# Slots, load order and buffer ring of two projections, and a preloaded last residual quarter, in a two-layer transformer kernel

**Trace summary.** One profiled execution on the slowest core, in us unless ns is written; L12 is line 12 of the kernel. 1 busy time (PEld: TensorE's weight loads), 2 busy tenths in 40 slices (PEclk: granted clock), 3 DMA queues, 4 the chain that ended last, 5 costly groups with the idle time before them and its releaser, 6 DMA issues.

```text
span 4903.9 us, 68904 instructions; the slowest of 8 cores (4879.8 to 4903.9 us)
## 1 busy us (share of the span) xinstructions
PE 4653.3 (95%) x24912; PEld 2304.4 (47%) x24912; DVE 1403.6 (29%) x3790; ACT 1118.6 (23%) x1823; POOL 321.3 (7%) x433
## 2 busy tenths in 40 slices
PE   7899999989999999999999886999999999999996
PEld 5566666654445444444444332444444444444442
DVE  4555555561116443433333111010011011001101
ACT  5555555550004211111111111000100110010001
POOL 0000000002211000000000222000000000001001
PEclk9999999999999999999999998999999999999998
DMA  5433333343346633334332645443563465347434
GB/s 169 106 91 98 91 98 91 89 111 101 103 107 192 144 76 78 67 67 82 76 74 61 172 131 147 152 172 130 200 202 135 157 216 178 128 181 218 160 124 143
DMA packets 215529, 627.46 MB, mean 128 GB/s; under 512 B 20320, under 2 KB 130048, under 8 KB 189984
## 3 DMA queue, kind: packets, MB, share of 16 engines
q1 hardware_dynamic: 181152, 481.36, 29.3%
q0 software_dynamic: 33472, 133.31, 14.6%
q10 hardware_dynamic: 576, 8.39, 0.5%
HBM read 588.40 MB, written 127.93 MB: 146 GB/s over the span
## 4 chain that ended last, share of the span: by engine, by line
PE 86%; DMA 9%; DVE 2%; issue 2%; ACT 1%; SPq 0%; POOL 0%; DVEq 0%; ACTq 0%; POOLq 0%
PE p_big L1133 15%; PE p_big L1346 12%; PE p_big L730 9%; PE p_m L1133 7%; PE p_big L1364 6%; PE p_m L1346 6%; DMA s_p<-FR 5%; PE p_big L719 4%; PE p_m L1364 3%; PE p_tr L1346 3%; PE p_st L1346 3%; PE p_big L823 2%; PE p_big L759 2%; PE p_big L812 2%; PE p_st L1364 2%; PE p_tr L1364 2%
## 5 line engine op out<-in xcount | busy, mean ns | idle before, releaser
L1133 PE MATMUL p_big<-Z,WS 128*128 128x512 bf16 x3424 | 748.3, 379 | 0.0
L1346 PE MATMUL p_big<-XB,WG 128*128 128x512 bf16 x2816 | 617.5, 380 | 23.8 <-DVE FR L1279 23.8
L730 PE MATMUL p_big<-XN,WQK 128*128 128x512 bf16 x2048 | 512.5, 379 | 20.5 <-ACT QT L890 19.1
L1133 PEld LDWEIGHTS p_big<-Z,WS 128*128 128x128 bf16 x3424 | 334.9, 98 | 403.0
L922 ACT ACTIVATE EB<-p_big,CEXPB 128x512 bf16<-128x512 f32 (+3 forms) x640 | 398.7, 624 | 393.3 <-PE p_big L759 389.5
L1346 PEld LDWEIGHTS p_big<-XB,WG 128*128 128x128 bf16 x2816 | 276.1, 98 | 358.2 <-issue 27.7
L1133 PE MATMUL p_m<-Z,WS 128*128 128x512 bf16 x1696 | 374.7, 379 | 0.0
L1379 ACT ACTIVATE SG<-p_big 128x512 bf16<-128x512 f32 x176 | 105.1, 597 | 1038.8 <-PE p_big L1346 1038.8
L1346 PE MATMUL p_m<-XB,WG 128*128 128x512 bf16 x1408 | 311.1, 379 | 0.0
L1364 PE MATMUL p_big<-WD,HQ 128*128 128x512 bf16 x1408 | 305.2, 379 | 0.0
L1412 DVE SCALAR_TENSOR_TENSOR HQ<-p_m,SG 128x512 bf16<-128x512 f32 x88 | 60.9, 692 | 836.3 <-PE p_m L1346 836.3
(11 more groups left out here) (200 smaller groups left out, 4844.9 us busy)
## 6 DMA issues: line engine op xcount, KB each, us to landing
WG<-s_wgu SPq DMA_DIRECT2D x86, 2048.0 KB, 8.1
WD<-s_wdn SPq DMA_DIRECT2D x64, 1408.0 KB, 7.1
s_wgu<-dqB_out SPq DMA_DIRECT2D x168, 256.0 KB, 2.3
WS<-ws POOLq DMA_DIRECT2D x80, 512.0 KB, 7.1
s_wdn<-dqE_out SPq DMA_DIRECT2D x88, 256.0 KB, 3.5
XT<-x SPq DMA_DIRECT2D x16, 1024.0 KB, 13.4
WQK<-wqk POOLq DMA_DIRECT2D x16, 1024.0 KB, 9.2
WS<-cw POOLq DMA_DIRECT2D x32, 512.0 KB, 10.2
```

Of the source, the lines that this page charges most:

```text
L730: i = t.matmul(bank, WQK[a % 2][:, m * 256 + o:m * 256 + o + 128], XN0[:, m * T + b * 512:m * T + (b + 1) * 512], start=(m == 0), stop=(m ...
L1133: i = t.matmul(BK[f % 6], WS[slot_e(e)][:, c * 128:(c + 1) * 128], Z[:, c * T + o:c * T + o + 512], start=(c == 0), stop=(c == NCH - 1))
L1346: i = t.matmul(BK[4 * up + n], WG[li % 3][:, c * 512 + n * 128:c * 512 + (n + 1) * 128], XB[tq % 2][:, c * 512:(c + 1) * 512], start=(c == ...
```

**Old kernel.**

| what | value |
|---|---|
| time, median of 3 runs | 4925.81 us (4908.83 to 5549.38) |
| time of the profiled execution | 4905.4 us, span 4903.9 us |
| spans of the eight cores | 4879.8 to 4903.9 us |
| PE busy | 4653.3 us, 95% of the span, mean granted clock 0.984 |
| PE, base and attention-out projection, 1080 to 1550 us | busy 434.77 of 470 us, granted clock 0.90, 0.96, 0.95, 0.97 in four stretches |
| scan's matmuls end, last stage's begin | 2719.4 us, 3032.0 us |
| granted clock 2703-2760, 2760-2860, 2860-2980, 2980-3030 us | 0.94, 0.97, 0.97, 0.74 |
| `OBR` load, issued at 2720.39 us | 24.23 us |
| 16 matmuls of one 512-column tile at full clock | 3.45 us |
| after the down projection's last matmul: VectorE's block operation | 0.76 us each, 16 in all, the last begun at 4894.2 us |

**Computes.**

```python
x = L0_attn_x                                   # [8, 2048, 2048]
# layer 0
xn = layernorm(x)
x = x + attention(xn, w_project, w_out)         # 16 heads of 128, causal softmax
      + (xn @ base_w.T + base_b + 2.0 * lora)   # top-2 of 8 experts of rank 16
# layer 1
xn = layernorm(x)
n = xn * rms_w / sqrt(mean(xn^2) + 1e-5)
a = sigmoid(n @ A_w.T + A_b); u = sigmoid(n @ D_w.T) * (n @ B_w.T)
c = silu(n @ Ca_w.T) * (n @ Cb_w.T)
h[t] = a[t] * h[t-1] + u[t]                     # scan along the 2048 tokens
scan = (c * h) @ out_w.T + out_b + xn
y = (silu(xn @ gate.T) * (xn @ up.T)) @ down.T  # 4-bit weights, inner width 5632
x = x + scan + y / sqrt(mean(y^2) + 1e-6)
```

**Patch.**

- Out projection of attention: 14 weight slots instead of 10. `CSLOT` maps the 32 pieces to slots. The four new slots lie where the router's tiles were and are used once these are read, so pieces 10 to 13 load during block 0. The first group has six tiles instead of four (base 0 to 5, then `wo` 0 to 5). The three buffers `XF` of block 3 are taken in another order, so that tile 0 doesn't go to the memory that the stores of block 2 are read from.
- Scan's out projection: loads go four tiles ahead instead of five, so that with six buffers a load waits for the store two tiles back. The first 512 columns of the bias row have a buffer of their own (`OBR0`), loaded during the scan stage. The remaining 1536 are waited for only at block 1.
- Last stage: the first matmuls of gate/up wait for their own PSUM bank's evacuation instead of all 64. The 16 `s_p1` blocks of the last quarter go to 16 buffers (`P1T`) of their own, loaded while the down projection runs. The square roots of the last quarter come as each tile is finished, VectorE's blocks behind them, and SyncE's queue does these 16 stores.

The diff, without places where only an index is renamed (`n % NWS` to `CSLOT[n]`, `XF[tt % 3]` to `XF[(tt + 1) % 3]`):

```diff
--- before.py
+++ after.py
@@ -366,12 +366,13 @@
 NWS = 10
+CSLOT = list(range(14)) + [0, 1] + list(range(2, 10)) + [0, 1, 2, 3, 4, 5, 10, 11]
 SCAN = 16 * 20
...
 def slot_e(e):
-    return (4 + e) % NWS
+    return e % NWS
@@ -461,20 +462,21 @@
 
-    WS = [at(f"WS{i}", [128, 2048], BF16, offset=R2 + 4096 * i) for i in range(NWS)]
+    WS = [at(f"WS{i}", [128, 2048], BF16, offset=o) for i, o in enumerate(
+        [R2 + 4096 * i for i in range(NWS)] + [R2 + 41088] + [R2 + 49280 + 4096 * i for i in range(3)])]
     RA = at("RA", [128, NCH * RAW], BF16, offset=R2 + 41088)
...
     MGT = at("MGT", [128, T], BF16, offset=R2 + 41088)
-    ZB = at("ZB", [128, D], BF16, offset=R2 + 41088)
+    ZB = at("ZB", [128, D], BF16, offset=R2 + 32768)
     MIDG = at("MIDG", [128, T], BF16, offset=R2 + 45184)
-    XB1 = [at(f"XB1{i}", [128, D], BF16, offset=R2 + 49280 + 4096 * i) for i in range(2)]
+    XB1 = [at(f"XB1{i}", [128, D], BF16, offset=R2 + (36864, 53376)[i]) for i in range(2)]
     BAL = at("BAL", [ER, 3 * 512], BF16, offset=R2 + 62592)
...
     BB = at("BB", [128, 512], F32, offset=DQO + 8192)
-    XF = [at(f"XF{i}", [128, D], F32, offset=o) for i, o in enumerate((DQO, R2 + 8192, R2 + 57472))]
+    XF = [at(f"XF{i}", [128, D], F32, offset=o) for i, o in enumerate((DQO, R2 + 24576, R2 + 57472))]
@@ -483,13 +485,15 @@
     FR = [at(f"FR{i}", [128, 512], F32, offset=DQO + 2048 * i) for i in range(6)]
-    OBR = at("OBR", [128, D], F32, offset=R0 + 48 * KB1)
+    OBR0 = at("OBR0", [128, 512], F32, offset=R2 + 63616)
+    OBR = at("OBR", [128, 3 * 512], F32, offset=R0 + 48 * KB1)
 
     XB = [at(f"XB{i}", [128, GUT], BF16, offset=R0 + 16 * KB1 * i) for i in range(2)]
-    WG = [at(f"WG{i}", [128, GUT], BF16, offset=o) for i, o in enumerate((R0 + 32 * KB1, R2, R2 + 16384))]
+    WG = [at(f"WG{i}", [128, GUT], BF16, offset=o) for i, o in enumerate((R0 + 32 * KB1, R2 + 24576, R2))]
     WD = [at(f"WD{i}", [128, DNT], BF16, offset=o) for i, o in enumerate((R1 + 44 * KB1, R0 + 48 * KB1))]
     HQ = at("HQ", [128, NGC * 512], BF16, offset=R1)
-    P1 = [at(f"P1{i}", [128, 512], F32, offset=R2 + 32768 + 2048 * i) for i in range(4)]
+    P1 = [at(f"P1{i}", [128, 512], F32, offset=R2 + 16384 + 2048 * i) for i in range(4)]
+    P1T = [at(f"P1T{i}", [128, 512], F32, offset=R2 + (24576 if i < 8 else -16384) + 2048 * i) for i in range(16)]
     YF = at("YF", [128, 4 * D], F32, offset=R2 + 41088)
@@ -561,18 +565,23 @@
             g.wait_ge(kb.sem("pj"), NI)
+        elif n < 14:
+            g.wait_ge(kb.sem("mtr"), 2)
+            g.wait_ge(kb.sem("mgt"), 1)
         else:
-            g.wait_ge(kb.sem("cwd"), n - NWS + 1)
-        CWV[n] = kb.inc(g.dma_start(out=WS[n % NWS][:], in_=ins["cw"][ob, part, :, q * 2048:(q + 1) * 2048]),
-                        f"wld_{n % NWS}", 16)
+            g.wait_ge(kb.sem("cwd"), max(m for m in range(n) if CSLOT[m] == CSLOT[n]) + 1)
+        CWV[n] = kb.inc(g.dma_start(out=WS[CSLOT[n]][:], in_=ins["cw"][ob, part, :, q * 2048:(q + 1) * 2048]),
+                        f"wld_{CSLOT[n]}", 16)
 
     def e_load(g, e):
-        if e < 8:
+        if e < 6:
             g.wait_ge(kb.sem("cwd"), 25 + e)
+        elif e < 8:
+            g.wait_ge(kb.sem("xn"), NT)
+            g.wait_ge(kb.sem("zn"), 2 * NT)
+            g.wait_ge(kb.sem("x1t_1"), 16 * 6)
         elif e < 10:
-            g.wait_ge(kb.sem("xn"), 14)
-            g.wait_ge(kb.sem("zn"), 28)
-            g.wait_ge(kb.sem("x1t_1"), 16 * 5)
+            g.wait_ge(kb.sem("ltx" if e == 9 else "ltz"), 30 if e == 9 else 32)
         elif e < 90:
@@ -626,17 +635,15 @@
             for tt in range(NT):
-                if ob > 0 and tt == (4 if ob < 3 else 0):
-                    for n in range(8 * ob + 6, 8 * ob + NWS):
-                        if n < 32:
-                            c_load(g, n)
+                if tt == 4 and ob < 3:
+                    for n in ((10, 11, 12, 13), (18, 19, 20, 21), (24, 25, 30, 31))[ob]:
+                        c_load(g, n)
                 add(ob, tt)
                 if ob == 3 and tt in (14, 15):
-                    for e in range(4 * (tt - 14), 4 * (tt - 14) + 4):
+                    for e in range(0, 4) if tt == 14 else range(4, 6):
                         e_load(g, e)
-            if ob < 3:
-                for n in range(8 * ob + NWS, 8 * ob + NWS + 4):
-                    c_load(g, n)
+            for n in ((14, 15, 16, 17), (22, 23), (26, 27, 28, 29), ())[ob]:
+                c_load(g, n)
@@ -649,16 +656,19 @@
         def load_tile(tt):
-            s = tt % 3
+            s = (tt + 1) % 3
             if tt >= 3:
...
                 sync.wait_ge(kb.sem(f"x1t_{s}"), 16 * (tt // 3))
-            elif tt == 0:
+            elif tt == 2:
                 for i in range(4):
...
                 sync.wait_ge(kb.sem("cwd"), 24)
+                sync.wait_ge(kb.sem("cf"), 48)
+            if tt < 12:
+                sync.wait_ge(kb.sem(f"x1s_{tt % 4}"), 16 * (8 + tt // 4 + 1))
             kb.inc(sync.dma_start(out=XF[s][:, 0:1536], in_=x1d[tt * 128:(tt + 1) * 128, 0:1536]), f"xtl_{s}", 16)
@@ -681,7 +691,8 @@
             sync.wait_ge(kb.sem("cst"), 48 + tt + 1)
-            kb.inc(sync.dma_start(out=rows(x1d, tt, 3), in_=XF[tt % 3][:, 1536:2048]), f"x1t_{tt % 3}", 16)
+            kb.inc(sync.dma_start(out=rows(x1d, tt, 3), in_=XF[(tt + 1) % 3][:, 1536:2048]),
+                   f"x1t_{(tt + 1) % 3}", 16)
             if tt % 4 == 1 and tt > 4:
@@ -798,7 +809,8 @@
                     t.wait_ge(kb.sem("oev"), 16 * NH)
-                    t.wait_ge(kb.sem("mdg"), 2)
+                    if k >= 6:
+                        t.wait_ge(kb.sem("mdg"), 2)
             elif k < 48:
@@ -836,8 +848,8 @@
                 item_mm(ii, m)
-        base(0, 2)
-        base(0, 3)
+        for tt in range(2, 6):
+            base(0, tt)
         t.wait_ge(kb.sem("mgt"), 1)
@@ -847,11 +859,11 @@
         for ob in range(3):
-            for gr in range(4):
-                for tt in range(4 * gr, 4 * gr + 4):
-                    if ob > 0 or gr > 0:
+            for a, b in ((0, 6), (6, 10), (10, 14), (14, 16)) if ob == 0 else ((0, 4), (4, 8), (8, 12), (12, 16)):
+                for tt in range(a, b):
+                    if ob > 0 or tt >= 6:
                         base(ob, tt)
-                for tt in range(4 * gr, 4 * gr + 4):
+                for tt in range(a, b):
                     wo(ob, tt)
@@ -1099,17 +1111,24 @@
     dq.place("E", DQO)
+    X1T = [kb.n(f"x1t_{i}") for i in range(3)]
 
...
     def _(g):
-        for e in range(8, 90):
+        for e in range(6, 90):
             e_load(g, e)
+            if e == 12:
+                g.wait_ge(kb.sem("xn"), NT)
+                g.wait_ge(kb.sem("zn"), 2 * NT)
+                for i in range(3):
+                    g.wait_ge(kb.sem(f"x1t_{i}"), X1T[i])
+                kb.inc(g.dma_start(out=OBR0[:], in_=row_all("out_b", 0, 512)), "obl0", 16)
 
...
         sync.wait_ge(kb.sem("zn"), 2 * NT)
-        sync.wait_ge(kb.sem("x1t_0"), 16 * 6)
+        sync.wait_ge(kb.sem("x1t_0"), 16 * 5)
         dq.pump_sync(sync, 48)
@@ -1202,15 +1221,18 @@
         g.wait_ge(kb.sem("ef"), SCAN)
-        kb.inc(g.dma_start(out=OBR[:], in_=row_all("out_b", 0, D)), "obl", 16)
-        g.wait_ge(kb.sem("obl"), 16)
+        kb.inc(g.dma_start(out=OBR[:], in_=row_all("out_b", 512, 3 * 512)), "obl", 16)
+        g.wait_ge(kb.sem("obl0"), 16)
         for kk in range(64):
...
             g.wait_ge(kb.sem("fa"), kk + 1)
-            kb.inc(g.tensor_tensor(FR[kk % 6][:], FR[kk % 6][:], OBR[:, ob * 512:(ob + 1) * 512], AL.add), "fb", 1)
+            if kk == 16:
+                g.wait_ge(kb.sem("obl"), 16)
+            row = OBR0[:] if ob == 0 else OBR[:, (ob - 1) * 512:ob * 512]
+            kb.inc(g.tensor_tensor(FR[kk % 6][:], FR[kk % 6][:], row, AL.add), "fb", 1)
@@ -1224,11 +1246,11 @@
 
-        for kk in range(5):
+        for kk in range(4):
             load(kk)
         for kk in range(64):
-            if kk + 5 < 64:
-                load(kk + 5)
+            if kk + 4 < 64:
+                load(kk + 4)
             sync.wait_ge(kb.sem("fev"), kk + 1)
@@ -1302,6 +1324,11 @@
                        f"wdl_{di % 2}", 16)
+        for o in range(48, 64):
+            ti, dg = o // 4 % 4, o % 4
+            sync.wait_ge(kb.sem("ov"), o + 1)
+            kb.inc(sync.dma_start(out=rows(out, 12 + ti, dg), in_=YF[:, ti * D + dg * 512:ti * D + (dg + 1) * 512]),
+                   "osl", 16)
@@ -1315,7 +1342,7 @@
             load(o)
-        for o in range(64):
+        for o in range(48):
             tq, ti, dg = o // 16, o // 4 % 4, o % 4
@@ -1323,8 +1350,12 @@
                    f"os_{ti}", 16)
-            if o + 4 < 64:
+            if o + 4 < 48:
                 load(o + 4)
+        for j in range(16):
+            if j % 8 == 0:
+                g.wait_ge(kb.sem("p6g" if j else "p6u"), 176 if j else 172)
```

(56 more changed lines are left out.)

**Forecast.** PE was taken to bound the kernel except at three places; gains of 86 + 31 + 26 = 143 us off 4905.4 to 4925.8 us gave 4762 to 4783, taken as 4772 us, range 4742 to 4812 us.

**Outcome.** The edit saved 3.3% of the run time.

| | before | after |
|---|---|---|
| profiled execution | 4905.4 us | 4745.85 us |
| spans of the eight cores | 4879.8 to 4903.9 us | 4736.3 to 4744.3 us |
| PE busy | 4653.3 us | 4621.8 us |
| mean granted clock, slowest core | 0.984 | 0.997 |
| median of 6 runs each, same chip | 5155.59 us | 5107.61 us |

Both medians contain executions in which the cores of one die, or of both, ran at a lower clock and took longer, so the change is read from the others, 4908.83, 4921.16 and 4925.81 us before and 4745.85 and 4756.16 us after. Their ratio is 0.9673, with a 95% interval from 0.9642 to 0.9705, which is 3.3% faster. On 4925.81 us that is 4765 us (4750 to 4781).

What follows compares the result with a forecast made beforehand.

Steps and rivals of the forecast that it cites:

- The step on the out projection: Scan's out projection: the load waiting for the store two tiles back overlaps both; 5 of 91 us excess stay, 86 us gained.
- The strongest argument for the other side: Scan's out projection: overlapping stores and loads grow, memory traffic holds it; only some 60 us left, 4855 us; within 2%: 0.05.
- The step on the bias row: Scan's out projection: the first tile waits for a 24.23 us bias load; counted within the 86 us gain.
- The step that failed by its size: Attention's out projection: fourteen slots and two more base tiles ahead cover nearly all 22.5 us of weight waits; 26 us gained.
- The step on the tail: End of last stage: last quarter preloaded, roots and twelve blocks mostly under the last matmuls, some 14 us remain; 31 us gained.
- The step on the scan stage: Scan stage: no PE idle time in the stage itself, so it keeps its length.

**Why the main mechanism was right and the sum too small.**

**The main cause.** Over half of the gain comes from the scan's out projection, where a queue waited for its own newest store. SyncE's queue held, for each tile, a load and a store in program order. With six buffers and loads five tiles ahead, the load needed the buffer of the store issued one step earlier, so the queue stood still for that store's whole flight. Along the chain of waits a flight took 4.19 us in the mean and, but for the first one (2.40 us), 3.34 us at the least. With 0.32 us of issue and small gaps that is 3.8 us or more, and exceeds TensorE's 3.45 us a tile. Loads four tiles ahead wait for a store one tile older. The stage fell from 305.9 to 221.0 us at the median core, and 64 tiles of 3.45 us are 221. Three runs show it: this edit alone, put into the kernel before, brought the stage to 231.2 us and the kernel from about 4910 to 4826 us; taken out of the changed kernel, it raised the stage to 278.8 us and the kernel from 4746 to 4825 us; and with five tiles ahead but a seventh buffer the stage was 221.0 us on every core. The Trainium skill's page "DMA: Bandwidth & Descriptors", section "Anatomy of one DMA — SWDGE (gpsimd) path", says of transfers from GpSimd's queue that the semaphore fires only when the last byte is confirmed in the target memory, with the longest delays where that is HBM. The stores here are issued by SyncE, and the trace does not part the confirmation from the transfer itself.

**The step on the out projection**: the forecast read the stage as held by the order of the queue, and took 86 us as the gain with 5 us left over. It was 91.8 us on the slowest core (84.9 us at the median), and nothing was left over. The strongest argument for the other side, that loads and stores grow once they overlap, was true in itself: medians rose from 3.3 and 3.7 us to 4.2 us. It cost nothing, as a flight of 4.2 us fits into the two tiles, 6.9 us, that the new order leaves it. Even the first two stores of the changed kernel, issued beside 6 MB of other loads, took 17.0 and 23.3 us without a wait of TensorE.

**The step on the bias row** (24.2 us for a row spread over 128 partitions, waited for before the first tile): the forecast had it within the 86 us, without a price of its own. Put back alone into the changed kernel it cost 9 us, a wait of 7.2 us and about 2 us of lower clock, since TensorE can fill six banks of PSUM, 20.7 us of matmuls, before it needs the row. It must not be added at its full length there. In the old order the stage never caught up: with loads five ahead, the early row and the gate matmuls' waits bank by bank together took 22 us off the scan's out projection and the last stage at the median core, with loads four ahead only 10 us.

**The step that failed by its size**: the attention's out projection, forecast at 26 us and measured at 37.0 us (36.7 us at the median core). I counted the 22.5 us of waits for weight pieces nearly whole, a few microseconds at the last block and hardly any clock. The waits of PE in this part fell by 26.5 us (34.7 to 8.2 us), about what was forecast for the whole part. The other 10.5 us is the lower clock behind the waits: PE's busy time in this part fell from 494.6 to 484.1 us for the same matmuls. Two groups of eight equal matmuls of the kernel before, ahead of and behind its wait of 8.44 us for a weight piece (start, length, what, wait before it), show how:

```profile
1224.02 1.89 PE L823 MATMUL p_big<-WS,OA 128*128 128x512 bf16 x8
1234.35 3.57 PE L823 MATMUL p_big<-WS,OA 128*128 128x512 bf16 x8 [8.44 <-DMA WS<-cw]
```

The granted clock was 1.00 from 1210 to 1225 us and 0.50 from 1234.3 to 1237.5 us, the lower of TensorE's two levels (1.2 and 2.4 GHz), and 1.00 again from 1241 us on. In the changed kernel it is 1.00 from 1150 us to the end of the part. The same effect was counted in the scan's out projection (17 us beyond the waits), and left out here. The Trainium skill's page "TensorE: Matmul & The Clock Gate", section "HAM oscillation — how this bites in real kernels", tells of a kernel in which each wait for a transfer drops the clock, so that the penalty is paid again behind each one. The trace agrees: about 0.4 us of slower matmuls for each us of wait in this part (10.5 us for 26.5 us), and 0.24 us in the scan's out projection (17.6 us for 73.9 us).

Which of the three edits there removed the waits is known in part. With a first group of four tiles again, the part took 497.2 us at the median core, so the group of six is worth 5.2 us; TensorE then waited 4.6 us for weight pieces, 2.2 us at the longest, so the waits of 8.4 and 8.7 us are gone without it. The weight slots and the order of the `XF` buffers were not run apart. In the trace the one wait for `XF` fell from 7.0 to 2.6 us.

**A term left out**: the last stage began right behind a wait of 23.8 us and ran its first matmuls at the lower clock (0.67 from 3032 to 3040 us). Without the wait it is 2.7 us shorter.

**The step on the tail**: forecast 31 us, measured 29.3 us on the slowest core and 25.2 us at the median. That the reloads were most of it was right: with the last blocks reloaded through four buffers again, 17.3 us were lost. But the forecast had twelve of VectorE's sixteen blocks mostly under the last matmuls, and four blocks with their stores, 14 us, behind them. In fact only one of the 16 blocks, 0.7 us each, ended ahead of the last matmul's end, and the tail still took only 16.4 us, of which the last block and its store are 6.4 us. That the number came close is luck: a term too small for the blocks and one too large for the stores nearly cancel.

**The step on the scan stage**, that it keeps its length: 1108.6 us in both.

**The sum** was 143 us and the gain 159.6 us on the slowest cores, 153 us at the median core (4893 to 4739 us). On the slowest cores the out projection of attention gave 11.0 us more than forecast, the scan's out projection 5.8 us more, the last stage 2.7 us that had no term, the tail 1.7 us less, and the changed kernel's first stages were 1.2 us longer. Part of the difference is the choice of rows: they came from the slowest core, whose scan's out projection (312.9 us) and tail (45.7 us) were the longest of the eight, while in the changed kernel the cores differ by 8 us only. The forecast, 4772 us with a range of 4742 to 4812 us, was a time in absolute microseconds, worked out from 4905.4 to 4925.8 us. The two executions from which the change is read, 4745.85 and 4756.16 us, lie inside the range. The median of six, 5107.61 us, lies far outside it, as that of the kernel before, 5155.59 us, lies 230 us above the start of the sum. What failed there is that starting time, and not a gain. The ratio of 0.9673 is within the 0.963 to 0.977 that the limits of 4742 and 4812 us are of 4925.81 us.

**What to carry to other kernels.**

With loads and stores of one ring in one in-order queue, the load must not need the buffer of the store just issued. Keep the loads at least two fewer ahead than there are buffers, so that each store has more than one tile's time to land. When more prefetch distance makes a stage slower, count this first. To price the TensorE waits of a part, take their length and add the slower matmuls behind them, 0.2 to 0.4 us for each us here. In a stage that can catch up, the length of one late load counts only beyond what PSUM banks or buffers already hide (9 us of the 24.2 us here). In a stage paced by a chain of stores it delays the chain.

**What the runs showed of the hardware.**

A store of 256 KB took 17.48 us from issue to landing when it was issued beside 6 MB of weight and activation loads, in the run with five tiles ahead and the early bias row (14.8 to 17.5 us over the eight cores), against a median of 3.8 us later in the same stage. A row of 2048 values spread over 128 partitions (1 MB written) took 24.2 us beside the same 6 MB of loads. The 1536 values of the changed kernel took 26.7 us beside such 6 MB, three stores and two loads of tiles, so the shorter row did not land sooner there. The 512 values loaded during the scan stage took 8.0 us. No run loads two lengths in the same traffic, so what the length alone costs is open.
